# Masked cross attention in a Perceiver block: keys of two batches made during the expert layer, and 49 weight loads issued by GpSimd

## The diff under test

The 49 small loads move from SyncE's queue to GpSimd's, behind GpSimd's split of the mask. The contexts of batches 0 and 1 are loaded, and their keys are made, inside the four turns of the expert loop, 401 columns of each batch in each turn, into buffers of their own; their stacking follows the issue of the last expert weights. After the loop the values of batch 0 come first, the layer norm and the queries of the first 128 tokens (batches 0 and 1) are made and stacked alone, and slots -2 and -1 hold only maxima. The transposes and queries of the other 896 tokens come after slot -1, and slot 0 waits for them at its second step. The two whole-buffer memsets of GpSimd shrink to half of their columns and stand behind the layer norm's `rstd`; the addition of the bias `co_b` moves from VectorE to GpSimd.

```diff
+        KH = [kh, nc.alloc_sbuf_tensor_at("kh1", [128, KPAD], F32R, offset=nat_at)]
+        KL = [kl, nc.alloc_sbuf_tensor_at("kl1", [128, KPAD], F32R, offset=nat_at + 4 * 1608)]
...
         def slots(slot):
-            for n in range(-2, BATCH + 1):
+            for n in range(BATCH + 1):
                 slot(n)
+        KW = 401
+        def early_keys_tensor(b, i):
+            T.wait_ge(ctxT_loaded[b], 16)
+            P["pk_p"].done(mm(bank(6 + b, KW), W["L1_xattn_ck_w"][:, :], ctxT[:, b, bass.ds((KW - 1) * i, KW)]), f"b{b}")
+        def early_keys_scalar(b, i):
+            at(S, "pk_p", f"b{b}", i)
+            P["pk_a"].done(S.activation(KH[b][:, bass.ds((KW - 1) * i, KW)], bank(6 + b, KW), ACT.Identity,
+                                        bias=COLS["L1_xattn_ck_b"][:, 0:1]), f"b{b}")
+        def early_keys_vector(b, i):
+            at(V, "pk_a", f"b{b}", i)
+            P["pk_v"].done(V.scalar_tensor_tensor(KL[b][:, bass.ds((KW - 1) * i, KW)], bank(6 + b, KW),
+                                                  COLS["L1_xattn_ck_b"][:, 0:1], KH[b][:, bass.ds((KW - 1) * i, KW)],
+                                                  ALU.add, ALU.subtract), f"b{b}")
+        def early_keys(keys, i):
+            return {(1, 0): lambda: keys(0, i), (3, 0): lambda: keys(1, i)}
...
         def _(sp):
             load_keys(1)
             load_values(1)
-            for t, src in WLOADS:
-                dst = t[:, :, :] if len(t.shape) == 3 else t[:, :]
-                sp.dma_start(dst, src).then_inc(loads, 16)
-            sp.wait_ge(consts_ready, 1)
-            for r in range(2):
-                for j in range(4):
-                    ch = 16 * (4 * r + j)
-                    sp.dma_start(co_w[32 * j:32 * j + 16, r, :], A["L1_xattn_co_w"][ch:ch + 16, :]).then_inc(loads, 16)
-                    sp.dma_start(cv_b[32 * j:32 * j + 16, r:r + 1],
-                                 A["L1_xattn_cv_b"][ch:ch + 16].rearrange("(p a) -> p a", a=1)).then_inc(loads, 16)
             sp.wait_ge(mask_split, 2)
...
-            sp.wait_ge(consts_ready, 1)
+            def first_contexts():
+                at(sp, "a0_p", "y")
+                for b in range(2):
+                    load_context(b)
+            moe_sync(sp, "e0", (...), first_contexts)
             sp.wait_ge(mask_saved, 32)
+            sp.wait_ge(stacks_ready, 2)
             for b in range(2):
-                load_context(b)
-            at(sp, "q3_v", "ql")
-            sp.wait_ge(stacks_ready, 4)
+                stack_keys(b)
+            at(sp, "q3_v", "ql0")
+            sp.wait_ge(stacks_ready, 3)
             for k, src in enumerate((qh, ql, qh)):
-                sp.dma_start(QS[k:128:4, :, :].bitcast(F32), src.bitcast(F32)).then_inc(qs_stacked, 16)
+                sp.dma_start(QS[k:128:4, :, 0:128].bitcast(F32), src[:, 0:128].bitcast(F32)).then_inc(qs_first, 16)
+            at(sp, "vals_p", "v2", 0)
+            load_context(2)
+            sync_slot(-1)
+            at(sp, "q3_v", "ql2")
+            for k, src in enumerate((qh, ql, qh)):
+                sp.dma_start(QS[k:128:4, :, 128:TOKENS].bitcast(F32), src[:, 128:TOKENS].bitcast(F32)).then_inc(qs_stacked, 16)
             slots(sync_slot)
...
         def _(g):
             G.tensor_tensor(mask_lo, mask_sb, mask_hi, ALU.subtract).then_inc(mask_split, 1)
+            for t, src in WLOADS:
+                dst = t[:, :, :] if len(t.shape) == 3 else t[:, :]
+                g.dma_start(dst, src).then_inc(loads, 16)
+            g.wait_ge(consts_ready, 1)
+            for r in range(2):
+                for j in range(4):
+                    ch = 16 * (4 * r + j)
+                    g.dma_start(co_w[32 * j:32 * j + 16, r, :], A["L1_xattn_co_w"][ch:ch + 16, :]).then_inc(loads, 16)
+                    g.dma_start(cv_b[32 * j:32 * j + 16, r:r + 1],
+                                A["L1_xattn_cv_b"][ch:ch + 16].rearrange("(p a) -> p a", a=1)).then_inc(loads, 16)
...
-            G.memset(VA[0], 1.0).then_inc(consts_ready, 1)
-            G.memset(VA[1], 1.0).then_inc(consts_ready, 1)
             ln_all_gpsimd(3)
-            g.wait_ge(qs_stacked, 16 * 3)
+            for va in VA:
+                G.memset(va[:, :, :, 16:32], 1.0).then_inc(consts_ready, 1)
+            g.wait_ge(qs_first, 16 * 3)
...
+            slot(-2)
+            slot(-1)
+            g.wait_ge(ln_T, 8)
+            G.tensor_tensor(u_all[:, :, :], u_all[:, :, :], rows_of("L1_xattn_co_b"), ALU.add).then_inc(co_biased, 1)
             slots(slot)
...
# TensorE
             with pe.Fori(0, EXPERTS // 2) as i:
-                moe_tensor("e0", True, i)
+                moe_tensor("e0", True, i, early_keys(early_keys_tensor, i))
...
+            pe.wait_ge(ln_xn, 3 * PAIRS + 1)
+            P["q3_p"].done(T.transpose(bank(6, 128), u_all[:, 0, :], ident), "T0")
+            at(T, "q3_v", "x0")
+            P["q3_p"].done(mm(bank(0, 128), W["L1_xattn_cq_w"][:, :], xT_all[:, 0:128]), "q0")
...
+                        if n == 0 and k == 1:
+                            at(T, "q3_v", "ql2")
...
+            slot(-2)
+            slot(-1)
+            pe.wait_ge(ln_xn, 4 * PAIRS)
+            for t in range(1, 4):
+                last = T.transpose(PS[:, 3584 + 128 * (t - 1):3584 + 128 * t], u_all[:, t, :], ident)
+            last.then_inc(ln_T, 1)
+            for t in range(4, 8):
+                last = T.transpose(PS[:, 3072 + 128 * (t - 4):3200 + 128 * (t - 4)], u_all[:, t, :], ident)
+            last.then_inc(ln_T, 1)
+            pe.wait_ge(ln_xT, 7)
+            P["q3_p"].done(mm(bank(7, 384), W["L1_xattn_cq_w"][:, :], xT_all[:, 128:512]), "q1")
+            pe.wait_ge(ln_xT, 8)
+            P["q3_p"].done(mm(bank(6), W["L1_xattn_cq_w"][:, :], xT_all[:, 512:1024]), "q2")
             slots(slot)
```

More of the change, by code:

```diff
@@ L104, in build @@
         tok_w = sb("tok_w", [128, PAIRS, EXPERTS])
+        small_at = nc.sbuf_base
         mask_at = nc.sbuf_base
@@ L138, in build @@
               nc.alloc_sbuf_tensor_at("KS2", [128, 4, KPAD], F32R, offset=nat_at)[:, :, :]]
-        qh, ql = kh[:, 0:TOKENS], kl[:, 0:TOKENS]
+        KH = [kh, nc.alloc_sbuf_tensor_at("kh1", [128, KPAD], F32R, offset=nat_at)]
+        KL = [kl, nc.alloc_sbuf_tensor_at("kl1", [128, KPAD], F32R, offset=nat_at + 4 * 1608)]
         QS = sb("QS", [128, 4, TOKENS], F32R)
@@ L142, in build @@
         QB.append(nc.alloc_sbuf_tensor_at("QB2", [128, 1024], F32R, offset=ffn_at))
+        qh, ql = nc.alloc_sbuf_tensor_at("q_hi", [128, TOKENS], F32R, offset=small_at)[:, :], QB[2][:, :]
         VA = [value_area.rearrange("p (k h c) -> p k h c", k=KT, h=HEADS // 2),
@@ L261, in build, with rows_of, ln_stats_vector @@
         V, T, S, G = nc.vector, nc.tensor, nc.scalar, nc.gpsimd
+        def rows_of(name):
+            return ROWS[name][:, :].unsqueeze(1).broadcast_to([128, PAIRS, 128])
         def mm(o, l, r, start=True, stop=True, **k):
             return T.matmul(o, l, r, start=start, stop=stop, **k)
-        def ln_all_vector(r, src, dst):
+        def ln_stats_vector(r, src):
             for t in range(PAIRS):
@@ L275, in ln_all_vector, with ln_apply_vector @@
             V.wait_ge(ln_rstd, r + 1)
-            for t in range(PAIRS):
+        def ln_apply_vector(src, dst, tiles):
+            for t in tiles:
                 V.tensor_scalar(dst[:, t, :], src[:, t, :], mv_all[:, t, 0:1], rstd_all[:, t:t + 1],
                                 ALU.subtract, ALU.mult).then_inc(ln_xn, 1)
+        def ln_all_vector(r, src, dst):
+            ln_stats_vector(r, src)
+            ln_apply_vector(src, dst, range(PAIRS))
             V.wait_ge(ln_xn, PAIRS * (r + 1))
@@ L590, in moe_load, with moe_sync @@
                 dma(b1[:, j, :], B1[bass.ds(e, 1), :].rearrange("e (c p) -> p (e c)", p=128))
-        def moe_sync(sp, name, srcs):
+        def moe_sync(sp, name, srcs, between=lambda: None):
             for j in range(2):
                 moe_load(name, srcs, j, j)
+            between()
             with sp.Fori(0, EXPERTS // 2 - 1) as i:
@@ L651, in moe_scalar, with moe_vector @@
                 beside.get((n, c), lambda: None)()
-        def moe_vector(name, gated, i, first=lambda: None):
+        def moe_vector(name, gated, i, first=lambda: None, beside={}):
             for j in range(2):
@@ L663, in moe_vector @@
                                                             bank(2 * (c % 2) + 1), ALU.mult), step_name("h", n, c))
+                    beside.get((n, c), lambda: None)()
                     continue
@@ L711, in build @@
         T_loaded = [sem(f"T_loaded{q}") for q in range(2)]
-        progress("q3_p", ["q0", "q1"])
-        progress("q3_v", ["qf0", "qf1", "qh", "ql"])
+        progress("q3_p", ["T0", "q0", "q1", "q2"])
+        progress("q3_v", ["x0"] + [f"{part}{j}" for j in range(3) for part in ("qf", "qh", "ql")])
+        progress("pk_p", ["b0", "b1"])
+        progress("pk_a", ["b0", "b1"])
+        progress("pk_v", ["b0", "b1"])
```

(114 more changed lines are left out.)

## The computation

```python
x = x + L0_xattn(layernorm(x), ctx_1024, Wq, bq, Wk, bk, Wv, bv)      # one head of 128
x = x + L0_attn(layernorm(x), ...)                                     # causal, 16 heads
x = x + L0_ffn(layernorm(x), gate, experts_w1, experts_w2, experts_w3) # 8 experts, top 2
x = x + L1_xattn(layernorm(x), ctx_1024, mask, ...)                    # below
x = x + L1_attn(layernorm(x), ...)
x = x + L1_ffn(layernorm(x), ...)

# L1_xattn: x (16, 64, 128), ctx (16, 1601, 128), mask (16, 1, 1, 1601), 16 heads of 8
q = split_heads(x @ cq_w + cq_b)
k = split_heads(ctx @ ck_w + ck_b)
v = split_heads(ctx @ cv_w + cv_b)
scores = einsum('bqhd,bkhd->bhqk', q, k) / sqrt(8) + mask
out = einsum('bhqk,bkhd->bqhd', softmax(scores), v)
# then @ co_w + co_b, + input, a normalisation, self attention, a feed-forward layer
```

## The kernel as it stood

| what | value |
|---|---|
| time, median of 3 (lowest, highest) | 1282.2 us (1277.72, 1285.16) |
| profiled execution: its own time, its span | 1281.95 us, 1280.2 us |
| granted clock over the span | 0.889 |
| busy share PE, DVE, ACT, POOL | 80%, 51%, 38%, 15% |
| chain that ended last: PE, DVE, ACT | 61%, 16%, 8% |
| reduction of one maxima step (192 of them) | 1217 ns |
| one record of a key projection, 128 in all, two for each chunk of keys | 607 ns |
| issues on SyncE's queue ahead of the mask parts | 33 of line 896, 16 of lines 903 and 904 |

### One profiled run, no edit

The page is one execution under the profiler, slowest core; times in us unless marked ns, Lnnn a source line. Parts: engine busy times, 40 slices in busy tenths (PEclk is TensorE's granted clock), DMA queues, the critical chain, the costliest instruction groups (busy, mean ns, idle before and its releaser), DMA issues.

```text
span 1280.2 us, 22033 instructions
## 1 busy us (share of the span) xinstructions
PE 1022.1 (80%) x9278; PEld 731.4 (57%) x9278; DVE 657.4 (51%) x1131; ACT 483.0 (38%) x622; POOL 196.8 (15%) x178
## 2 busy tenths in 40 slices
PE   3687777899873699999999999999658634848888
PEld 2355456787761266666666666666436412547776
DVE  4133655343343556666666676664166367763111
ACT  0234332222232146666666656666304200402333
POOL 2000430211212001111111111110141013200110
PEclk9799887999996579999999999999877766859999
DMA  8585000101201333333333333330000100001110
GB/s 278 187 314 207 2 1 1 50 25 43 83 0 53 141 123 108 111 130 110 107 107 108 139 137 123 108 108 18 1 1 2 33 0 1 2 0 34 34 33 17
DMA packets 41349, 98.52 MB, mean 77 GB/s; under 512 B 9976, under 2 KB 24960, under 8 KB 41264
## 3 DMA queue, kind: packets, MB, share of 16 engines
q1 hardware_dynamic: 41264, 97.29, 22.1%
HBM read 55.50 MB, written 0.73 MB: 44 GB/s over the span
## 4 chain that ended last, share of the span: by engine, by line
PE 61%; DVE 16%; ACT 8%; issue 5%; SPq 4%; DMA 3%; POOL 3%; DVEq 0%; POOLq 0%; ACTq 0%
PE PS L264 57%; DVE kl L1493 3%; ACT kh L1081 3%; ACT PT L1094 3%; DVE prT L1497 2%; SPq L896 2%; PE PS L357 2%; DVE mx L1508 2%; DMA ctxT<-in_ctx_T 1%; PE PS L294 1%; POOL rstd_all L283 1%; DVE x L667 1%; DVE u_all L277 1%; DMA work_area<-in_ctx_T 1%; DVE stats_all L269 1%
## 5 line engine op out<-in xcount | busy, mean ns | idle before, releaser
L1508 DVE TENSOR_REDUCE mx<-PS 128x2 f32<-128x1024 f32 x192 | 230.7, 1217 | 85.1 <-PE PS L264 85.0
L1094 ACT ACTIVATE PT<-PS 128x1024 f32<-128x1024 f32 (+1 forms) x208 | 212.4, 1021 | 95.2 <-PE PS L264 94.0
L264 PE MATMUL PS<-QB,QS 128*128 128x512 f32 x576 | 159.4, 425 | 23.7 <-DVE wcol L655 21.7
L264 PE MATMUL PS<-QB,KS 128*128 128x256 f32 (+1 forms) x832 | 166.8, 323 | 9.2 <-ACT PT L1094 8.5
L264 PEld LDWEIGHTS PS<-QB,QS 128*128 128x128 f32 x576 | 110.3, 202 | 60.7 <-issue 26.8
L264 PEld LDWEIGHTS PS<-QB,KS 128*128 128x128 f32 (+1 forms) x832 | 116.5, 187 | 43.5 <-issue 31.8
L264 PE MATMUL PS<-PT,work_area 128*32 128x128 f32 (+1 forms) x3328 | 135.3, 281 | 0.5 <-ACT PT L1094 0.5
L264 PE MATMUL PS<-KS,QB 64*128 64x512 f32 (+1 forms) x512 | 110.8, 462 | 13.1 <-DMA KS<-kl 9.5
L667 DVE SCALAR_TENSOR_TENSOR x<-PS,wcol,x 128x128 f32<-128x128 f32 x128 | 44.9, 351 | 138.1 <-PE PS L264 134.7
L264 PE MATMUL PS<-nat_area,work_area 128*128 128x128 f32 (+2 forms) x1312 | 100.8, 261 | 17.2 <-DVE work_area L662 5.9
L264 PEld LDWEIGHTS PS<-nat_area,work_area 128*64 128x64 f32 (+1 forms) x1312 | 96.3, 165 | 31.3 <-ACT work_area L395 12.3
(11 more groups left out here) (237 smaller groups left out, 1255.5 us busy)
## 6 DMA issues: line engine op xcount, KB each, us to landing
KS<-kh SPq DMA_DIRECT2D x32, 800.5 KB
ctxT<-in_ctx_T SPq DMA_DIRECT2D x24, 800.5 KB, 4.4
nat_area<-in_ctx_tiles SPq DMA_DIRECT2D x16, 832.0 KB, 6.6
KS<-kl SPq DMA_DIRECT2D x16, 800.5 KB
work_area<-in_ctx_T SPq DMA_DIRECT2D x8, 800.5 KB, 10.2
nat_area<-in_L_ffn_experts_w SPq DMA_DIRECT2D x24, 256.0 KB, 3.3
nat_area<-in_L_ffn_W SPq DMA_DIRECT2D x16, 256.0 KB, 3.0
KS<-mask_parts SPq DMA_DIRECT2D x32, 50.1 KB
```

The lines of the kernel that those rows point to most:

```text
L264: return T.matmul(o, l, r, start=start, stop=stop, **k)
L1094: P["exp_a"].done(S.activation(PT[0:rows, par, :], PS[0:rows, 1024:2048], ACT.Exp), f"e{k}")
L1508: ins = V.reduce_max(by_pair[:, :, j // 3, j % 3:j % 3 + 1], src, AX)
```

## A guess before measuring

The prediction took two pipeline fills to be bound by order, not an engine's rate. From 1282 us it took 8 (loads), added 7 (projections) and took 29 (passage less slot 0's costs): 1252 us, range 1236 to 1268 us.

## Measured

The edit saved 3.2% of the run time.

| what | before | after |
|---|---|---|
| median | 1281.39 us (4 runs, 1277.72 to 1285.16) | 1241.32 us (4 runs, 1237.10 to 1243.82) |
| ratio after / before | | 0.9684, 95% interval 0.9644 to 0.9723 |
| profiled execution, its span | 1281.95, 1280.2 us | 1237.10, 1235.3 us |
| granted clock over the span | 0.889 | 0.910 |

What follows compares the result with a forecast made beforehand.

Steps and rivals of the forecast that it cites:

- The moved loads: Start of the kernel: SyncE's queue without the 49 small loads starts the third pair's context some 15 us earlier, 8 us gain.
- PE and DMA near full: Behind the start: weight bytes share the DMA engines with the earlier context, PE and DMA near full, so only 8 us counted.
- The strongest rival: GpSimd's queue: issues at 2.1 us, not 0.43 us, keep VectorE waiting, about 1290 us; slower by over 0.5% given 0.04.
- The projections inside the expert loop: Expert loop: PE busy 81.00 of 90 us, so eight more projections nearly serial, about 0.9 us each, 7 us cost.
- The passage from the loop to the maxima: Loop's end to nm: about 15 us, then 13 reductions in 16 us, some 32 us instead of 69.
- The start of slot 0: Slot 0, after the first nm: other queries hold it about 6 us, and a longer low clock costs 2 us.
- the sign of the clock: Slot 0: the forecast claimed a low clock for longer than before, 2 us of cost.
- The stretch behind the last maxima: Last nm to the kernel's end: the forecast has no term for it.
- Its main term: Passage from the expert loop's end to nm: some 32 us instead of 69.

## Review

### Why the gain was 40 us where 30 us were forecast

**The moved loads (8 us of gain forecast): this step failed, they gave no gain that can be measured.** The forecast was that SyncE, free of 49 loads, sends the third pair's context some 15 us earlier. It did so for one half of that context only. SyncE's issues from 18 us on, before (lines 847 transposed, 851 natural context) and then after (890 transposed, 894 natural):

```profile
45.41 1.22 SPq L847 DMA_DIRECT2D ctxT<-in_ctx_T  x2
46.68 1.70 SPq L851 DMA_DIRECT2D nat_area<-in_ctx_tiles  x2
48.43 1.15 SPq L847 DMA_DIRECT2D work_area<-in_ctx_T  x2
```

```profile
25.27 0.33 SPq L948 DMA_DIRECT2D mask_parts<-kh  x1
...
28.57 0.83 SPq L890 DMA_DIRECT2D ctxT<-in_ctx_T  x2
44.95 0.80 SPq L894 DMA_DIRECT2D nat_area<-in_ctx_tiles  x2
45.80 2.25 SPq L890 DMA_DIRECT2D work_area<-in_ctx_T  x2
```

The transposed context goes out at 28.57 us instead of 45.41 us. The natural context next in the queue waits until TensorE has finished the values of the first pair, at 44.95 us, and the fourth pair's context waits behind it. The 33 us of issuing had stood in front of a wait of nearly the same length, so that taking them away uncovered the wait: four of the six transfers start within 3 us of their old time. With the loads alone moved in the kernel before, the time was 1278.3 us against 1278.7 us, ratio 1.0001 (0.9978 to 1.0024), so a gain of more than 3 us lies outside its interval. The Trainium skill, "DMA: Bandwidth & Descriptors", section "Issuing engines are not separate DMA queues", says that transfers issued from several engines interleave on the same 16 DMA engines and that only issue time is saved; this run agrees, as 33 us of issue time left SyncE's queue and nothing was gained. The forecast also called PE and DMA near full behind that start; from 50 to 110 us PE was busy 75 to 85% of the time and DMA stood at 0.79 to 0.80.

**The strongest rival (GpSimd issues at 2.1 us each) did not come.** No row of the trace before gave that 2.1 us, as GpSimd issued no transfer there. An issue took 0.53 us, and the last of the 49 began at 51.49 us, long before VectorE needed them.

**The projections inside the expert loop (7 us of cost forecast): mis-sized, 3.1 us in the first trace and 4.5 us at a like clock.** The loop went from 175.2 to 178.3 us, and took 178.4 us with all queries ahead of the maxima and 180.9 us in a second execution of the changed kernel. The windows of the last turn, which ran at the same clock, before and then after (stretch, its us, busy us of PE, PEld, DVE, ACT and POOL, granted clock, DMA share, GB/s):

```profile
336.30:379.40 43.10, 39.29 (x224) 33.05 (x224) 16.94 (x34) 9.57 (x16) 4.61 (x4) 0.96 0.15 53
```

```profile
334.70:379.20 44.50, 40.63 (x228) 33.71 (x228) 18.24 (x36) 10.77 (x18) 4.62 (x4) 0.96 0.37 130
```

At this like clock two projections lengthen the last turn by 1.4 us and PE's busy time in it by 1.3 us, and the first two turns grew by 1.0 and 1.1 us. Only the third turn of the first trace was no longer than before, 43.7 us against 43.9 us, because its granted clock was 1.00 where it was 0.96 before; in the second execution it ran at 0.96 and took 45.0 us. With that turn the four add up to 4.5 us, about 0.6 us for each projection. The forecast had taken 0.9 us, scaled from the 1.14 us in which the chain passes through a chunk of 512 keys, from its projection's start to ScalarE's read of it. That is how long one chunk takes to come through, and not what it costs its neighbours on PE. In the forecast's sum the -8 us of the loads and these +7 us nearly cancelled. Neither term held, so it was luck that start and loop together came out near its -1 us (-0.2 us in the first two traces).

**The passage from the loop to the maxima (37 us of gain forecast): right, 37.8 us, and this is the main cause of the result.** From the loop's end to the negated maxima of batch 0 it took 68.6 us before and 30.8 us after. The variants split it; the two parts that they undo are the projections inside the loop and the first tile's queries made and stacked alone. Keys (early) tells whether the eight projections stay in the loop, queries (split) whether the first tile's queries go alone, and the columns are us after the loop's end or, for the third, between the two events:

| kernel | keys | queries | first maximum | its 13 steps | first `nm` |
|---|---|---|---|---|---|
| before | no | no | 45.6 | 23.0 | 68.6 |
| both parts undone | no | no | 39.9 | 14.5 | 54.4 |
| keys behind the loop | no | split | 36.7 | 14.4 | 51.1 |
| the same, queries first in the queue | no | split | 26.4 | 14.5 | 40.9 |
| all queries ahead | early | no | 26.6 | 14.5 | 41.1 |
| changed | early | split | 16.3 | 14.5 | 30.8 |

The forecast's 15 us to the first maximum and 16 us for the reductions were 16.3 and 14.5 us. The 13 steps of batch 0 shrink by 8.5 us in every kernel in which the keys of batch 1 no longer stand between them; that needs no early keys, only keys made ahead of slot -2. The rest, 29.3 us, is how long the first maximum waits for both its operands. Before, keys and queries shared one buffer, so the keys could be written only after the queries' stacking had landed at 402.81 us, and went through one PSUM bank in turns of 3.6 us. With separate buffers and two banks they run beside each other, and the later one decides. One more piece stood on the chain before: the addition of the bias `co_b` held VectorE from 402.91 to 405.86 us, while the high part of the first keys was ready at 403.53 us, so about 2.3 us went by before their low part could start. With both parts undone the kernel took 1257.5 us (ratio 0.9819); with either one undone 1256.7 us and 1255.2 us (0.9838 and 0.9794). So neither the early keys nor the small first query brings much alone, and together they bring some 14 to 17 us.

The early place in the expert loop, which gives the change its name, brings little once the issue order is right. With the keys behind the loop and SyncE's order as it was the time was 1256.7 us, but that was the issue order: the queries' three small transfers stood behind six key transfers of 800 KB and landed at 409.8 us. The Trainium skill, "DMA: Bandwidth & Descriptors", section "Two DMAs through the same engine are not ordered", says that descriptors of one queue of one DMA engine start in order; the trace agrees, as the last of those transfers landed 6.71 us after its issue, where it took 1.92 us in the changed kernel, with no key transfer close ahead of it. With the queries issued first and the keys still behind the loop the kernel took 1244.9 us, ratio 0.9736 (0.9710 to 0.9762), beside 0.9713 (0.9688 to 0.9738) for the changed kernel on the same chip. So about 33 of the 35 us measured there by the medians need no projection in the loop; the two traces, counted from the loop's start, put the loop's share at 5.4 us. What each of separate buffers, two banks, the moved memsets and the moved addition of the bias gives of the first 14 us was not tried apart.

**The start of slot 0 (8 us of cost forecast: 6 us of waiting for the later queries, 2 us of low clock): missed, nothing was lost.** The wait is there, and costs 3.0 us, though the low clock lasted only 6.8 us of slot 0 in the changed kernel and 10.0 us with all queries ahead of the maxima: with all queries ahead of the maxima the 15 slots take 433.5 us instead of 436.5 us, and all of it lies in slot 0, 26.6 us instead of 29.5 us. But slot 0 of the kernel before was as long, 29.6 us. It spent 13.4 us at the low clock and, compared with the kernel with all queries ahead, ran 14 more matmul records, some of them for values of batch 0 that were left over at its start. How the 3.0 us split between these two was not tried apart. Windows before and then after, from the first `nm` to the second:

```profile
448.20:477.60 29.40, 28.43 (x230) 18.14 (x230) 18.05 (x20) 14.51 (x18) 0.00 (x0) 0.78 0.37 130
```

```profile
410.20:439.50 29.30, 26.50 (x228) 16.25 (x229) 22.36 (x28) 11.92 (x15) 4.25 (x2) 0.89 0.38 135
```

The granted clock of this slot rose from 0.78 to 0.89. Before, the slot ran its first 13.6 us at 0.51; after, the clock was back at 1.00 from 417.3 us, 7 us into the slot. The forecast had the sign of the clock wrong.

**The stretch behind the last maxima (put at nothing in the forecast): 5 to 7 us of gain.** No instruction differs there but one wait. In the four profiled executions with the queries ahead of the maxima (before, loads alone, all queries ahead, both undone) it took 395.2 to 395.8 us, in the four with the queries split 388.8 to 391.0 us. The windows of its first two parts, before and then after:

```profile
884.60:931.10 46.50, 33.65 (x409) 25.04 (x408) 5.47 (x6) 19.94 (x23) 4.40 (x8) 0.89 0.05 13
931.10:1028.20 97.10, 64.76 (x580) 45.15 (x580) 55.47 (x111) 23.93 (x26) 18.34 (x10) 0.77 0.05 12
```

```profile
846.50:891.40 44.90, 31.12 (x409) 23.04 (x408) 5.46 (x6) 19.94 (x23) 4.40 (x8) 0.92 0.05 13
891.40:986.00 94.60, 62.21 (x580) 42.68 (x580) 55.41 (x111) 23.93 (x26) 18.33 (x10) 0.80 0.05 12
```

The counts of PE, DVE and ACT instructions are the same. Over the whole stretch PE is busy 271.5 to 272.7 us in the first four executions and 266.2 to 268.9 us in the others, while DVE (175.4 to 175.6 us) and ACT (104.5 to 104.6 us) stay. So the gain there is the clock's. Why the clock falls at other instructions in the kernels with split queries was not found: the two groups also differ in how long after the first `nm` the clock returned (about 7 us against 10 to 13 us), but no run isolates that.

By the first two traces the account is: start and loop -0.2 us, passage -37.8 us, slots -0.1 us, the end -6.8 us, together 44.9 us, of which the medians show 40.1 us and, on the other chip, 35.4 us. The forecast had -1, -37, +8 and 0 us for the same parts, 30 us in all. Its main term held. The two misses behind it, 8 us at the start of slot 0 and 6.8 us at the end, point the same way, and they are why 40 us came where 30 us were forecast.

### What to carry to other kernels

A queue that is freed gains only up to the next wait in it: before pricing it, look up what the issue behind the one that moves forward waits for. Where a stage starts on two operands, price both paths and take the later one; speeding up one of them shows almost nothing, and the small transfer that is needed first must be issued first. Look for buffers shared between two producers at a stage's start before moving work into an earlier stage, since here issue order and separate buffers kept most of the gain without the move, 33 of 35 us by the medians.

### What the runs showed of the hardware

An issue of a small load from GpSimd's queue took 0.53 us, beside 0.43 us from SyncE's. TensorE's granted clock around the first slot was at its lower level (0.50, which is 1.2 GHz) and rose to 1.00 (2.4 GHz) in every kernel. In the kernel before, PE was busy 20.00 of 24.0 us at 0.50 and 13.01 of 13.6 us at 0.51 ahead of the rise; in the changed kernel 10.23 of 15.3 us at 0.50 and 6.24 of 7.3 us at 0.53. And the same instructions behind the last maxima took 395.2 to 395.8 us in four kernels and 388.8 to 391.0 us in the other four executions, with PE busy for some 3 to 6 us less and the other engines as before.
